# Row sums by 32 x 32 turns on VectorE, GpSimd without rounding, and the last unit cut three to one

## The chip, the core and the metric

The kernel runs on one core of a Trainium2 chip. Its engines are TensorE (PE; PEld is its weight load), VectorE (DVE), ScalarE (ACT), GpSimd (POOL) and SyncE (SP), which issues every DMA. The metric is the device time of one launch in microseconds (us); lower is better.

## What is computed

```python
deg = jnp.sum(adj_matrix, axis=1)                # adj is 4096 x 4096
dinv = (deg + 1.0) ** (-0.5)
aug = dinv[:, None] * (adj_matrix + jnp.eye(n)) * dinv[None, :]
y = jax.nn.relu(aug @ x @ weight)                # x is 4096 x 256, weight 256 x 256
out = _layernorm(x + y, axis=-1)                 # all in float32
```

The kernel drops the left dinv and puts its inverse into the residual and the epsilon. A column tile of adj (128 columns) can be multiplied only once the row sum of the same 128 nodes is known, since x is scaled by their dinv.

## The kernel before

**The product.** TensorE needs adj with its columns on partitions. So each block of adj is loaded turned ("raw", the tensor `in_at`), and the plain one ("nat", `in_nat`) is loaded besides, for the row sums alone. A float32 product is made of three fp32r products: raw is split into `hi` (a rounding copy, L509 on ScalarE, L487 on GpSimd) and `lo` = raw - hi (L648, VectorE), and the scaled x into y_hi (L540, ScalarE) and y_lo (L707, VectorE). L936, L937 and L940 are the three matmuls, 128 x 512 each.

**Units.** A unit is 128 x 2048 of raw, 1 MiB, and 24 matmuls: four places i (512 rows of the result each), two halves c of the 256 features, three products. Units 0 to 47 are wide: half the rows against one column tile, in eight passes that alternate between HIGHER (rows 2048 and up) and LOWER. Units 48 to 63 are row units: four column tiles against 512 rows, two units for a row block. After each row block come the product with the weight (`turn`, L991 to L993), the residual, and the layernorm. At the end of a pass the eight PSUM banks `z` are added into `zacc` (`spill`, L733), and the next pass may write a bank only when it has been spilled. The column tiles 0 to 3 come first in units 0, 1, 4, 5; then tile 4 in unit 8 and 5 in 9, tiles 6 to 8 in units 12 to 14.

**Buffers.** raw has four slots, hi and lo two. `load_raw` of unit n waits for lo of unit n - 4; hi of unit n waits for the matmuls of unit n - 2. nat has nine places.

**Row sums.** Each nat piece is summed by ScalarE (L528, an accumulating copy) or VectorE (L680) into a column of `natsum`. `degrees` (L697), a root on ScalarE (L533), and four small operations of `refine` (L684 to L688) give dinv. For row blocks 6 and 7 the part of the sums over column tiles 6 to 23 is taken from the turned blocks: VectorE adds the raw units up in `colsum` (L665), and `sum_degrees` on TensorE (L904) sums over partitions by matmuls with a column of ones, ahead of unit 42; `take_degrees` (L715) copies the result.

**GpSimd** adds the identity on the diagonal blocks (L478) and rounds the second half of units 2 to 24 (`POOLED`, L487).

**The last unit** (`multiply_last`, L976 to L978) is worked in two row halves of 256 columns. The matmuls of the weight product of the first half (`turn_last`, L1004, plain fp32) stand between those of the second. After the very last product the residual, the statistics, the root and the normalisation of the last tiles follow one by one.

**The order.** Each wide unit has eight steps of a common count `now` (four for each half; units 0 and 1 have sixteen). Unit n from 2 on begins at step 32 + 8 (n - 2), and its halves are rounded at its fourth and eighth step. The tables (`SUM_AT`, `ROOT_AT`, `HIGH_AT`, `COLUMNS_AT` and so on) say at which step an engine does each small work; `LOAD_AFTER` and `XS_AFTER` say after which raw transfer SyncE issues a nat or x transfer. Every engine works strictly in this order.

Of the kernel before, what the change touches and what calls it, by code (L numbers as in the profile page):

```python
# [53 lines left out]
SUMMED_BLOCKS = (6, 7)  # L54
DEGREES_AT = OPENS[-1]


SUMS = (4, 6)
SUMMED_TILES = (6, 24)
# [17 lines left out]
for tile in range(2, 24):  # L77
    NATS += [(tile, 1, 0, 0, 2048), (tile, 1, 1, 0, 2048)]
for tile in range(24, 32, 2):
    NATS += [(tile, 2, 0, 0, SUMMED_TILES[0] * P), (tile, 2, 1, SUMMED_TILES[1] * P - R, 2048)]  # L80
# [970 lines left out]
```

## Time and profile before

| | |
|---|---|
| three timed runs | 407.25, 405.11, 407.19 us; median 407.19 |
| the profiled execution | 404.56 us, of it a span of 402.8 |
| granted TensorE clock, mean | 0.991 |
| PE busy | 388.2 us, 96% |
| DVE, ACT, POOL busy | 300.2, 267.9, 57.9 us |
| DMA | 137.97 MB, mean 343 GB/s |

A busy PE tells little by itself, since matmuls overlap: a record of a 128 x 512 matmul lasts 390 ns, but the next begins 227 ns after it. What counts is the distance of their starts, and the idle times. DMA moves about 420 GB/s in nearly every slice to 260 us, and under half of that in the row units.

### The profile page before, as it was taken

What the parts mean: (1) busy time and instruction counts of PE and PEld (TensorE: products, weight loads), DVE (VectorE), ACT (ScalarE), POOL (GpSimd) and SP (SyncE); (2) the same over time, 40 slices, a digit from 0 to 9 for tenths busy, and PEclk for the clock granted to TensorE, in tenths of its full rate; (3) what the DMA queues carried; (4) which work ended last, traced back from release to release, by engine and by line L of the source; (5) the groups of instructions that cost most, each with busy time, mean ns of one, the idle gap of its engine ahead of it and who ended that gap; (6) DMA issues with size and microseconds to landing.
All of it is one profiled execution on the core that took longest, in us unless ns stands there. A gap on an engine that the chain in (4) does not pass through costs nothing.

```text
span 402.8 us, 5222 instructions
## 1 busy us (share of the span) xinstructions
PE 388.2 (96%) x1830; PEld 325.0 (81%) x1830; DVE 300.2 (75%) x519; ACT 267.9 (67%) x381; POOL 57.9 (14%) x61
## 2 busy tenths in 40 slices
PE   8899699999999999999999999999999999999992
PEld 8678588888887888888888888888888888888891
DVE  2789866977878984648797679558568788878874
ACT  4765574756587287968879968897664576458522
POOL 0034123223233541000021020000000002020000
PEclk9999899999999999999999999999999999999997
DMA  8999999999999999999999999999993353557112
GB/s 300 423 420 418 421 417 421 421 417 421 421 420 416 419 419 424 417 418 422 417 424 421 412 413 405 412 408 391 395 347 144 128 186 117 199 166 245 59 55 104
DMA packets 30090, 137.97 MB, mean 343 GB/s; under 512 B 2544, under 2 KB 2544, under 8 KB 18416
## 3 DMA queue, kind: packets, MB, share of 16 engines
q1 hardware_dynamic: 30064, 137.64, 85.5%
q8 instruction: 15, 0.25, 0.2%
q14 instruction: 11, 0.09, 0.1%
HBM read 133.43 MB, written 4.19 MB: 342 GB/s over the span
## 4 chain that ended last, share of the span: by engine, by line
PE 87%; DMA 7%; DVE 3%; SPq 1%; ACT 1%; issue 1%; ACTq 0%; DVEq 0%
PE z L936 26%; PE z L937 26%; PE z L940 26%; DMA early<-in_nat 4%; DMA raw<-in_at 3%; PE z L993 2%; PE z L992 2%; PE z L991 2%; DVE lo L648 1%; PE z L1004 1%; SPq L417 1%; DVE natsum L680 1%; PE z L978 0%; PE z L977 0%; PE z L976 0%
## 5 line engine op out<-in xcount | busy, mean ns | idle before, releaser
L648 DVE TENSOR_TENSOR lo<-raw,hi 128x1024 fp32r<-128x1024 f32 (+1 forms) x132 | 157.8, 1209 | 48.8 <-ACT hi L509 46.5
L509 ACT ACTIVATE hi<-raw 128x1024 fp32r<-128x1024 f32 (+1 forms) x109 | 110.0, 1022 | 39.1 <-POOL raw L478 18.4
L936 PE MATMUL z<-hi,y_soon 128*128 128x512 f32 x256 | 101.1, 395 | 5.2 <-ACT y_soon L540 3.3
L937 PE MATMUL z<-lo,y_soon 128*128 128x512 f32 x256 | 100.4, 392 | 0.0
L940 PE MATMUL z<-hi,y_soon 128*128 128x512 f32 x256 | 100.3, 392 | 0.0
L936 PE MATMUL z<-hi,y_late 128*128 128x512 f32 x248 | 96.7, 390 | 0.0
L937 PE MATMUL z<-lo,y_late 128*128 128x512 f32 x248 | 96.6, 389 | 0.0
L940 PE MATMUL z<-hi,y_late 128*128 128x512 f32 x248 | 96.5, 389 | 0.0
L528 ACT ACTIVATE natx<-natx 128x2048 f32<-128x2048 f32 (+3 forms) x44 | 64.6, 1469 | 7.1 <-DMA natx<-in_nat 7.0
L936 PEld LDWEIGHTS z<-hi,y_soon 128*128 128x128 f32 x256 | 48.3, 189 | 17.5 <-DVE lo L648 4.1
L478 POOL TENSOR_TENSOR raw<-raw,ident 128x128 f32<-128x128 f32 x32 | 23.7, 748 | 242.2 <-DMA raw<-in_at 242.2
L940 PEld LDWEIGHTS z<-hi,y_soon 128*128 128x128 f32 x256 | 48.5, 189 | 10.8 <-DVE y_soon L707 0.4
L937 PEld LDWEIGHTS z<-lo,y_soon 128*128 128x128 f32 x256 | 48.5, 189 | 9.9
L940 PEld LDWEIGHTS z<-hi,y_late 128*128 128x128 f32 x248 | 46.5, 188 | 9.7
L936 PEld LDWEIGHTS z<-hi,y_late 128*128 128x128 f32 x248 | 46.6, 188 | 9.5
L937 PEld LDWEIGHTS z<-lo,y_late 128*128 128x128 f32 x248 | 46.6, 188 | 9.4
L528 ACT ACTIVATE early<-early 128x2048 f32<-128x2048 f32 (+1 forms) x20 | 34.8, 1742 | 16.3 <-DMA early<-in_nat 16.3
L487 POOL CAST hi<-raw 128x1024 fp32r<-128x1024 f32 x23 | 33.6, 1460 | 61.6 <-PE z L940 53.4
L733 DVE TENSOR_TENSOR zacc<-zacc,z 128x512 f32<-128x512 f32 x40 | 25.5, 684 | 2.0 <-PE z L940 2.0
L533 ACT ACTIVATE root<-var 128x4 f32<-128x4 f32 x8 | 1.7, 207 | 35.2 <-DVE var L801 35.2
L665 DVE TENSOR_TENSOR colsum<-colsum,raw 128x1024 f32<-128x1024 f32 x16 | 20.0, 1253 | 0.0
L782 DVE SCALAR_TENSOR_TENSOR natx<-z,natx 128x256 f32<-128x256 f32 x32 | 12.1, 419 | 7.8 <-PE z L993 7.0
(67 smaller groups left out, 307.1 us busy)
## 6 DMA issues: line engine op xcount, KB each, us to landing
raw<-in_at SPq DMA_DIRECT2D x62, 1024.0 KB, 11.6
natx<-in_nat SPq DMA_DIRECT2D x29, 1024.0 KB, 13.4
early<-in_nat SPq DMA_DIRECT2D x20, 1024.0 KB, 14.3
xs<-in_x SPq DMA_DIRECT2D x16, 256.0 KB, 13.0
natx<-in_x SPq DMA_DIRECT2D x8, 512.0 KB, 10.7
out<-natx SPq DMA_DIRECT2D x7, 512.0 KB, 5.4
natx<-in_nat SPq DMA_DIRECT2D x4, 768.0 KB, 10.9
natx<-in_nat SPq DMA_DIRECT2D x4, 512.0 KB, 4.9
```

Source lines behind the costliest of these rows:

```text
L478: last = nc.gpsimd.tensor_tensor(a, a, ident[:, :], ALU.add)
L487: nc.gpsimd.tensor_copy(split_at(hi, n, HALF, HALF), raw_at(n, HALF, HALF)).then_inc(hi_pooled, 1)
L509: nc.scalar.activation(split_at(hi, n, h * size, size), raw_at(n, h * size, size), ACT.Copy).then_inc(hi_ready, 1)
L528: last = nc.scalar.activation(own, own, ACT.Copy, accum_out=natsum[:, t + i, col:col + 1])
L648: nc.vector.tensor_tensor(split_at(lo, n, h * size, size), raw_at(n, h * size, size), split_at(hi_f, n, h * size, size), ALU.subtract).the ...
L665: nc.vector.tensor_tensor(colsum[:, :], colsum[:, :], raw_at(n, col, size), ALU.add).then_inc(summed, 1)
L733: nc.vector.tensor_tensor(to, to, z[s][c][:, :], ALU.add).then_inc(spilled_v, 1)
L782: last = nc.vector.scalar_tensor_tensor(out=xe[:, t, :], in0=product(e, t), scalar=0.0, in1=xe[:, t, :], op0=ALU.max, op1=ALU.add)
L936: nc.tensor.matmul(z[s][c][:, :], y_hi, hi[:, a:a + RB], start=opens, stop=False)
L937: nc.tensor.matmul(z[s][c][:, :], y_hi, lo[:, a:a + RB], start=False, stop=False)
L940: done = nc.tensor.matmul(z[s][c][:, :], y_lo, hi[:, a:a + RB], start=False, stop=closes)
L991: nc.tensor.matmul(product(e, t), z_hi, w_hi, start=(c == 0), stop=False)
```

## The change

1. `POOLED` is empty: ScalarE makes all of `hi`.
2. A second group of column sums: row blocks 2 and 3 (tiles 8 to 15) take the sum over column tiles 0 to 3 from units 2 to 5. Their first nat piece becomes 1536 columns instead of 2048. As before, `load_raw` waits until a slot has been summed, and now for units 2 to 5 too.
3. The sum over partitions is no longer TensorE's. `take_degrees(i)` turns 32 x 32 squares of `colsum` on VectorE, reduces each over its 32, and copies the partial sums into four columns of `natsum` by 16 copies of 32 x 8. It is done at step 88 and at step 354. Unit 42 takes its four places in the plain order.
4. The last unit is cut into three row tiles and one: matmuls of 384 columns and then of 128.
5. All tables of the order are new.

```diff
--- before.py
+++ after.py
@@ -51,12 +51,11 @@
-SUMMED_BLOCKS = (6, 7)
-DEGREES_AT = OPENS[-1]
-SUMS = (4, 6)
-SUMMED_TILES = (6, 24)
+COLUMN_SUMS = [((2, 3), LOWER, 0, 4), ((6, 7), HIGHER, 6, 24)]
+SUMMED_UNITS = [[n for n in range(W0) if WIDE[n][0] == half and a <= WIDE[n][1] < b] for _, half, a, b in COLUMN_SUMS]
+SUMMED_SIZE = 2 * RB
+Q = 32
@@ -75,9 +74,9 @@
 for tile in range(2, 24):
-    NATS += [(tile, 1, 0, 0, 2048), (tile, 1, 1, 0, 2048)]
+    NATS += [(tile, 1, 0, COLUMN_SUMS[0][3] * P if tile // TB in COLUMN_SUMS[0][0] else 0, 2048), (tile, 1, 1, 0, 2048)]
@@ -137,15 +136,15 @@
-POOLED = range(2, 25)
+POOLED = ()
 TRANSFERS = [(0, 0), (0, 1), (1, 0), (1, 1)] + [(n, None) for n in range(2, UNITS)]
-LOAD_AFTER = [0, 1, 1, 4, 5, 7, 7, 8, 9, 10, 10, 13, 13, 13, 13, 15, 15, 18, 18, 19, 20, 20, 21, 21, 21, 24, 24, 26,
+LOAD_AFTER = [0, 2, 2, 5, 6, 6, 7, 8, 9, 10, 11, 13, 13, 13, 13, 16, 16, 17, 17, 18, 18, 19, 19, 20, 21, 22, 24, 26,
...
@@ -154,26 +153,26 @@
-SUM_AT = [0, 1, 1, 10, 19, 19, 36, 50, 60, 60, 70, 83, 88, 91, 101, 102, 109, 109, 126, 129, 141, 150, 150, 162, 174,
+SUM_AT = [0, 1, 3, 14, 20, 20, 49, 55, 56, 66, 72, 77, 90, 93, 108, 109, 111, 113, 132, 133, 139, 152, 152, 152, 158,
...
-COLUMN_UNITS = [n for n in range(W0) if pass_of(n) in SUMS and n != OPENS[SUMS[0]]]
+COLUMN_UNITS = [n for units in SUMMED_UNITS for n in units[1:]]
...
-COLUMNS_AT = [155, 164, 176, 176, 185, 204, 277, 289, 297, 307, 310, 314, 327, 331, 333, 347, 353]
-DEGREES_STEP = 367
+COLUMNS_AT = [45, 64, 71, 152, 160, 170, 175, 186, 190, 278, 283, 284, 292, 301, 316, 322, 326, 334, 341, 350]
+PARTIAL_AT = [88, 354]
@@ -287,19 +286,16 @@
         HALVES = [(0, TB // 2), (TB // 2, TB)]
+        LAST_TILES = [(0, TB - 1), (TB - 1, TB)]
...
-        def order(n):
-            return [1, 2, 3, 0] if n == DEGREES_AT else [0, 1, 2, 3]
+        SUMMED = {n: i + 1 for i, n in enumerate(COLUMN_UNITS)}
+        SUMMED.update({units[0]: SUMMED[units[1]] for units in SUMMED_UNITS})
@@ -383,11 +379,8 @@
                     sp.wait_ge(lo_ready, split_done(m, 3))
-                    if m < W0:
-                        need = SUMMED[m + 1] if m == SUM_START else SUMMED[m]
-                        if need:
-                            sp.wait_ge(summed, need)
+                    if m in SUMMED:
+                        sp.wait_ge(summed, SUMMED[m])
@@ -638,9 +634,7 @@
-            for k in range(SUMMED_BLOCKS[0]):
-                last = nc.vector.memset(natsum[:, k * TB:(k + 1) * TB, SUM_COLS - 1:SUM_COLS], 1.0)
-            last.then_inc(consts, 1)
+            nc.vector.memset(natsum[:, :, SUM_COLS - 1:SUM_COLS], 1.0).then_inc(consts, 1)
@@ -708,12 +703,21 @@
-            def take_degrees():
-                dve.wait_ge(deg_summed, 1)
-                a, b = SUMMED_BLOCKS[0] * TB, (SUMMED_BLOCKS[-1] + 1) * TB
-                link(nc.vector.tensor_scalar(natsum[:, a:b, SUM_COLS - 1], z[0][0][:, 0:b - a], 1.0, None, ALU.add))
-                nc.vector.sem_inc(deg_read, 1)
+            def take_degrees(i):
+                blocks = COLUMN_SUMS[i][0]
+                a, b = blocks[0] * TB, (blocks[-1] + 1) * TB
+                dve.wait_ge(summed, SUMMED[SUMMED_UNITS[i][-1]])
+                link(nc.vector.transpose(colturn[:, :], colsum[:, :]))
+                link(nc.vector.tensor_reduce(colpart[:, :], colturn[:, :].rearrange("p (b r) -> p b r", r=Q), AX.X,
+                                             ALU.add))
+                parts = colpart[:, :].rearrange("p (t j) -> p t j", j=P // Q)
+                for j in range(P // Q):
+                    for g in range(P // Q):
+                        last = nc.vector.tensor_copy(natsum[j * Q:(j + 1) * Q, a:b, SUM_COLS - 2 - g],
+                                                     parts[g * Q:(g + 1) * Q, :, j])
+                link(last)
@@ -744,7 +748,7 @@
             def add_last(h, c):
-                a, b = HALVES[h]
+                a, b = LAST_TILES[h]
@@ -820,8 +824,8 @@
-                if now == DEGREES_STEP:
-                    take_degrees()
+                for i in at_step(PARTIAL_AT, now):
+                    take_degrees(i)
@@ -866,14 +870,14 @@
-            residual(last, *HALVES[0])
+            residual(last, *LAST_TILES[0])
             statistics(last, *HALVES[0])
             add_last(1, 1)
-            aggregate(last, *HALVES[0])
-            for t in range(*HALVES[1]):
-                residual(last, t, t + 1)
-                statistics(last, t, t + 1)
-                aggregate(last, t, t + 1)
+            statistics(last, HALVES[0][1], LAST_TILES[0][1])
+            aggregate(last, *LAST_TILES[0])
+            residual(last, *LAST_TILES[1])
+            statistics(last, *LAST_TILES[1])
+            aggregate(last, *LAST_TILES[1])
             variance(last)
@@ -896,18 +900,9 @@
-            def sum_degrees():
-                freed(pass_of(DEGREES_AT) - 1, 0, 0)
-                pe.wait_ge(summed, SUMMED[W0 - 1])
-                for i in range(len(SUMMED_BLOCKS) * TB):
-                    last = nc.tensor.matmul(z[0][0][:, i:i + 1], colsum[:, i * P:(i + 1) * P], ones[:, :],
-                                            start=True, stop=True)
-                last.then_inc(deg_summed, 1)
@@ -953,7 +943,7 @@
                 n, s = LAST, (1, ROWBLOCKS - 1)[r]
-                a, b = HALVES[r]
+                a, b = LAST_TILES[r]
@@ -996,7 +986,7 @@
             def turn_last(h, c):
-                a, b = HALVES[h]
+                a, b = LAST_TILES[h]
@@ -1008,8 +998,6 @@
             for n in range(W0):
-                if n == DEGREES_AT:
-                    sum_degrees()
                 multiply(n)
```

The first place is VectorE where dinv of column tile 3 is made, ahead of unit 5. Before:

```order
L680 TENSOR_REDUCE natsum<-early 128x1
L648 TENSOR_TENSOR lo<-raw,hi 128x1024
L680 TENSOR_REDUCE natsum<-early 128x1
L697 TENSOR_REDUCE deg<-natsum 128x1
L684 RECIPROCAL inv<-root 128x1
L685 SCALAR_TENSOR_TENSOR tmp<-inv 128x1
L687 TENSOR_TENSOR tmp<-tmp,deg 128x1
L688 SCALAR_TENSOR_TENSOR dinv<-tmp,inv 128x1
L707 SCALAR_TENSOR_TENSOR y_soon<-xs,dinv,y_soon 128x256
```

And after:

```order
L675 TENSOR_REDUCE natsum<-early 128x1 x2
L692 TENSOR_REDUCE deg<-natsum 128x1
L679 RECIPROCAL inv<-root 128x1
L680 SCALAR_TENSOR_TENSOR tmp<-inv 128x1
L682 TENSOR_TENSOR tmp<-tmp,deg 128x1
L683 SCALAR_TENSOR_TENSOR dinv<-tmp,inv 128x1
L642 TENSOR_TENSOR lo<-raw,hi 128x1024
L702 SCALAR_TENSOR_TENSOR y_soon<-xs,dinv,y_soon 128x256
L642 TENSOR_TENSOR lo<-raw,hi 128x1024
L660 TENSOR_TENSOR colsum<-colsum,raw 128x1024
```

The first half of lo of unit 5 has moved from ahead of dinv to behind it, and a column sum, for which `load_raw` of unit 8 waits, stands behind the second half.

The second place is VectorE after the change at step 88, between lo of unit 8 and lo of unit 9; dinv there is that of column tile 5.

```order
L702 SCALAR_TENSOR_TENSOR y_soon<-xs,dinv,y_soon 128x256
L642 TENSOR_TENSOR lo<-raw,hi 128x1024
L712 STREAM_TRANSPOSE colturn<-colsum 128x1024
L713 TENSOR_REDUCE colpart<-colturn 128x32
L718 COPY natsum<-colpart 32x8 x16
L692 TENSOR_REDUCE deg<-natsum 128x1
L679 RECIPROCAL inv<-root 128x1
L680 SCALAR_TENSOR_TENSOR tmp<-inv 128x1
L682 TENSOR_TENSOR tmp<-tmp,deg 128x1
L683 SCALAR_TENSOR_TENSOR dinv<-tmp,inv 128x1
L642 TENSOR_TENSOR lo<-raw,hi 128x1024
```

Before, nothing like the three rows L712 to L718 stood between two lo.

The third place is VectorE around the end of unit 41. Before (z00 to z31 are the PSUM banks, place and half):

```order
L648 TENSOR_TENSOR lo<-raw,hi 128x1024 x2
L665 TENSOR_TENSOR colsum<-colsum,raw 128x1024
L733 TENSOR_TENSOR zacc<-zacc,z00 128x512
L733 TENSOR_TENSOR zacc<-zacc,z01 128x512
L733 TENSOR_TENSOR zacc<-zacc,z10 128x512
L733 TENSOR_TENSOR zacc<-zacc,z11 128x512
L648 TENSOR_TENSOR lo<-raw,hi 128x1024 x2
```

And after:

```order
L660 TENSOR_TENSOR colsum<-colsum,raw 128x1024
L642 TENSOR_TENSOR lo<-raw,hi 128x1024
L712 STREAM_TRANSPOSE colturn<-colsum 128x1024
L713 TENSOR_REDUCE colpart<-colturn 128x32
L718 COPY natsum<-colpart 32x8 x16
L642 TENSOR_TENSOR lo<-raw,hi 128x1024
L737 TENSOR_TENSOR zacc<-zacc,z00 128x512
L737 TENSOR_TENSOR zacc<-zacc,z01 128x512
L642 TENSOR_TENSOR lo<-raw,hi 128x1024
L737 TENSOR_TENSOR zacc<-zacc,z10 128x512
L737 TENSOR_TENSOR zacc<-zacc,z11 128x512
```

The turn, the reduction and the 16 copies now stand between lo of unit 41 and lo of unit 42, ahead of the spill of the first bank.

## Rows read from the trace of the kernel before

**Rows 1.** Windows of 20 us: busy us (count) of PE, PEld, DVE, ACT, POOL; clock, DMA.

```profile
60.00:80.00 20.00, 20.00 (x90) 16.57 (x89) 16.64 (x25) 12.11 (x16) 4.99 (x6) 1.00 1.01 420
260.00:280.00 20.00, 20.00 (x89) 16.54 (x89) 12.80 (x28) 17.86 (x33) 0.00 (x0) 1.00 1.03 401
```

**Rows 2.** Waits of PE: us in total, times, longest.

```profile
PE z L936 <- ACT y_soon L540: 3.3, 1, 3.3
```

**Rows 3.** Timeline of PE, from unit 5: start, us, ..., idle before.

```profile
45.49 0.47 PE L936 MATMUL z<-hi,y_soon 128*128 128x512 f32 x1 [3.28 <-ACT y_soon L540]
...
47.02 0.61 PE L936 MATMUL z<-hi,y_soon 128*128 128x512 f32 x1
...
50.42 0.41 PE L940 MATMUL z<-hi,y_soon 128*128 128x512 f32 x1
```

**Rows 4.** Timelines of ACT, POOL and DVE ahead of unit 5.

```profile
41.16 1.06 ACT L528 ACTIVATE early<-early 128x1024 f32<-128x1024 f32 x1 [1.34 <-DMA early<-in_nat]
...
43.74 1.05 POOL L487 CAST hi<-raw 128x1024 fp32r<-128x1024 f32 x1 [4.76 <-DMA raw<-in_at]
...
43.92 0.88 DVE L688 SCALAR_TENSOR_TENSOR dinv<-tmp,inv 128x1 f32<-128x1 f32 x1
```

**Rows 5.** Timeline of SP's queue: nat of tile 3; raw of unit 8.

```profile
23.05 1.63 SPq L417 DMA_DIRECT2D early<-in_nat  x2
...
38.11 0.33 SPq L400 DMA_DIRECT2D raw<-in_at  x1
```

**Rows 6.** Groups by line: count, busy us, mean ns, idle before.

```profile
L509 ACT ACTIVATE hi<-raw 128x1024 fp32r<-128x1024 f32 (+1 forms) x109 | 110.0, 1022 | 39.1 <-POOL raw L478 18.4 <-DMA raw<-in_at 13.1 <-PE z L940 6.6
L665 DVE TENSOR_TENSOR colsum<-colsum,raw 128x1024 f32<-128x1024 f32 x16 | 20.0, 1253 | 0.0
L680 DVE TENSOR_REDUCE natsum<-early 128x1 f32<-128x1024 f32 x4 | 4.9, 1216 | 0.7 <-DMA early<-in_nat 0.6
L797 DVE BATCH_NORM_AGGREGATE moments<-stats 128x2 f32<-128x6 f32 x32 | 3.2, 157 | 0.1
```

**Rows 7.** Timeline of ACT: the last sum and y_hi of tile 8.

```profile
90.47 1.91 ACT L528 ACTIVATE natx<-natx 128x2048 f32<-128x2048 f32 x1
...
93.74 0.49 ACT L540 ACTIVATE y_soon<-xs,dinv 128x256 fp32r<-128x256 f32 x1
```

**Rows 8.** Timelines of ACT and DVE around unit 41.

```profile
240.73 3.08 ACT L509 ACTIVATE hi<-raw 128x1024 fp32r<-128x1024 f32 x3 [2.98 <-POOL raw L478]
...
241.83 2.36 DVE L648 TENSOR_TENSOR lo<-raw,hi 128x1024 fp32r<-128x1024 f32 x2 [1.51 <-ACT hi L509]
...
245.24 2.48 DVE L733 TENSOR_TENSOR zacc<-zacc,z 128x512 f32<-128x512 f32 x4
```

**Rows 9.** Timeline of PE ahead of unit 42.

```profile
248.92 1.84 PE L904 MATMUL z<-ones,colsum 128*128 128x1 f32 x16
250.62 0.49 PE L936 MATMUL z<-hi,y_late 128*128 128x512 f32 x1
```

**Rows 10.** Timeline of PE in the last unit.

```profile
385.28 0.28 PE L976 MATMUL z<-hi,y_late 128*128 128x256 f32 x1
...
389.48 0.28 PE L978 MATMUL z<-hi,y_late 128*128 128x256 f32 x1
389.60 1.89 PE L1004 MATMUL z<-ws,zacc 128*128 128x256 f32 x8
391.14 0.47 PE L976 MATMUL z<-hi,y_late 128*128 128x256 f32 x1
...
393.50 0.28 PE L978 MATMUL z<-hi,y_late 128*128 128x256 f32 x1
394.39 1.13 PE L1004 MATMUL z<-ws,zacc 128*128 128x256 f32 x4 [0.61 <-DVE zacc L752]
```

**Rows 11.** Timeline of DVE behind the last product.

```profile
395.23 0.42 DVE L782 SCALAR_TENSOR_TENSOR natx<-z,natx 128x256 f32<-128x256 f32 x1 [0.73 <-PE z L1004]
...
397.50 0.16 DVE L801 TENSOR_TENSOR var<-moments,deps 128x4 f32<-128x4 f32 x1
```

More of the change, by code:

```diff
@@ L472, in add_identity @@
             def add_identity(n):
-                pool.wait_ge(raw_loaded[n % RAW_SLOTS], raw_count(n))
+                if n == 1 and DIAG[n][-1] < TB // 2:
+                    pool.wait_ge(second_raw, 16)
+                else:
+                    pool.wait_ge(raw_loaded[n % RAW_SLOTS], raw_count(n))
                 for i in DIAG[n]:
@@ L655, in sum_turned @@
             def sum_turned(n):
-                if pass_of(n) not in SUMS or n == SUM_START:
-                    return
-                col, size = SUMMED_BLOCKS[0] % ROWBLOCKS * RB, len(SUMMED_BLOCKS) * RB
-                if n == SUM_START + 1:
-                    nc.vector.tensor_tensor(colsum[:, :], raw_at(n - 1, col, size), raw_at(n, col, size),
-                                            ALU.add).then_inc(summed, 1)
-                else:
-                    dve.wait_ge(summed, SUMMED[n] - 1)
-                    nc.vector.tensor_tensor(colsum[:, :], colsum[:, :], raw_at(n, col, size),
-                                            ALU.add).then_inc(summed, 1)
+                for (blocks, _, _, _), units in zip(COLUMN_SUMS, SUMMED_UNITS):
+                    if n not in units:
+                        continue
+                    col = blocks[0] % ROWBLOCKS * RB
+                    if n == units[1]:
+                        nc.vector.tensor_tensor(colsum[:, :], raw_at(units[0], col, SUMMED_SIZE),
+                                                raw_at(n, col, SUMMED_SIZE), ALU.add).then_inc(summed, 1)
+                    else:
+                        dve.wait_ge(summed, SUMMED[n] - 1)
+                        nc.vector.tensor_tensor(colsum[:, :], colsum[:, :], raw_at(n, col, SUMMED_SIZE),
+                                                ALU.add).then_inc(summed, 1)
             def sum_nat(m):
@@ L786, in statistics @@
             def statistics(e, a=0, b=TB):
-                dve.wait_ge(added, e + 1 + max(a - 1, 0))
+                dve.wait_ge(added, e + 1 + (a == LAST_TILES[1][0]))
                 for t in range(a, b):
@@ L897, in freed @@
                     pe.wait_ge(spilled_v, 2 * ROWBLOCKS + (i - 2) * ROWBLOCKS * CT + s * CT + c + 1)
-            def sum_degrees():
-                freed(pass_of(DEGREES_AT) - 1, 0, 0)
-                pe.wait_ge(summed, SUMMED[W0 - 1])
-                for i in range(len(SUMMED_BLOCKS) * TB):
-                    last = nc.tensor.matmul(z[0][0][:, i:i + 1], colsum[:, i * P:(i + 1) * P], ones[:, :],
-                                            start=True, stop=True)
-                last.then_inc(deg_summed, 1)
             def multiply(n, e=None):
-                for i in order(n):
+                for i in range(TB):
                     k, jt = subtiles(n)[i]
@@ L942, in multiply @@
                             done.then_inc(closed, 1)
-                    if order(n) == [0, 1, 2, 3]:
-                        if i % 2:
-                            done.then_inc(halves_used, 1)
-                    elif i == 0:
-                        done.then_inc(halves_used, 2)
+                    if i % 2:
+                        done.then_inc(halves_used, 1)
                 if e is not None:
```

44 lines of the change are left out of this document (19 added, 25 removed).

## The prediction

> **What bounds the kernel now.** I read the windows first, then what PE waited for, then the timelines at each wait. From unit 5 on PE has no idle time that a view shows: a window of 20 us is 20.00 busy [rows 1], and the longest wait of PE is one of 3.3 us for y_hi [rows 2], ahead of unit 5 at 45.49 [rows 3]. The starts confirm it: from 45.49 to the start of the L904 group at 248.92 [rows 3, 9] there are 37 units of 24 matmuls. Of them eight, from 47.02 to 50.42, stand 0.425 us apart [rows 3], the clock being at its lower level, 1.2 GHz, behind the wait. At the pitch of the others, 0.227, that stretch cost 8 x 0.2 = 1.6 us more. (248.92 - 45.49 - 1.6) / 888 = 0.227 us: one pitch throughout, 5.45 us a unit. So the time is: when unit 5 starts, plus fixed PE work, plus what PE loses after it, plus the tail. Less DMA, or a faster VectorE, is worth nothing by itself.
>
> Unit 5 waits for DMA. The second nat piece of tile 3 is issued at about 23.5 (the second of the pair from 23.05) [rows 5], and ScalarE gets it only at 41.16 [rows 4]: the queue holds 18 us of transfers. From there 4.3 us of sums, root and dinv lead to 45.49.
>
> **The change part by part.** The sum is made against the profiled execution, 404.56 us, span 402.8.
>
> *Unit 5.* The new SP order puts exactly the same transfers ahead of that nat piece, so I leave its landing at 41.1. The first units start later now (ScalarE rounds the first quarter of unit 0 ahead of the first root, and nat of tiles 1 and 2 come behind a raw transfer that they preceded): by my count unit 1 about 1.2 us later, unit 4 at about 37.3. All of this ends in the wait for tile 3, whose 3.3 us [rows 2] are its cover; it would cost something only from a delay of 3.3 us on. Behind the landing: dinv's last small operation took 0.88 us beside GpSimd's rounding, which began 0.18 us earlier [rows 4], against 0.157 for a small operation [rows 6]. Without rounding that gives back 0.7. But lo of the first half of unit 5 now stands behind dinv: 1.2 us, where y_hi and its handover took 0.65. Net -0.3: unit 5 at about 45.2.
>
> *The clock.* PE's pause ahead of unit 5 shrinks from 3.3 us to about 2.4 (late start, earlier end). Behind 3.3 us the clock fell. At 2.4 us no row tells; bounds: 0 and -1.6. I take -1.6, as the shorter pause leaves PE busy for most of the time on both sides.
>
> *Rounding by ScalarE.* 23 halves of 1.02 us (mean 1022 ns [rows 6]) are 23.5 us more on ScalarE in units 2 to 24, about 3.8 per 20 us. At 60 to 80 it was busy 12.1 of 20, so 16. At 260 to 280, where GpSimd rounds nothing, it was busy 17.9 and PE 20.00 [rows 1]. Hidden: 0.
>
> *Column sums of blocks 2 and 3.* 8 pieces lose 0.25 MiB each, 2 MiB, at 420 GB/s [rows 1] 5 us of DMA: nothing directly. Three column sums of 1.25 us [rows 6] are added to VectorE. The raw slots of units 3 to 5 are released later: raw of unit 8, issued at 38.11 [rows 5], must now wait for a column sum behind lo of unit 5, about 48.3. Queued behind it on SP are nat of tile 5 and all later raw. At that moment 3.4 us of earlier transfers are still on the way (18.75 MiB by 51.7, counted from 14.5 MiB at 41.1 and 2.5 us per MiB), so DMA doesn't run dry: 0. If it did, it would cost the gap.
>
> *The sum over partitions.* PE loses the L904 group: 250.62 - 248.92 = 1.70 us on the path [rows 9]. VectorE gets, twice, a turn, a reduction and 16 copies. No row shows a turn; the nearest with 1024 columns take 1.22 to 1.25 us [rows 6], and I take 1.25 (bounds 0.6 and 2.5). The reduction is like L680, 1.22 [rows 6]. A copy of 8 columns is like L797's 157 ns; with handover 0.17 (bounds 0.1 and 0.3), 16 are 2.7. Together 5.2 us, bounds 3.4 and 8.5, in which VectorE makes no lo.
>
> The Trainium skill, page "VectorE: DVE Perf Modes", section "Two Vector instructions with no wait between them", states that an instruction whose start quadrant differs from the last one's waits until all earlier ones have finished. The 16 copies change quadrants each time, so by it they cannot overlap; no run here shows it yet. Were they to overlap, the block would be 1 us shorter.
>
> First block (step 88). PE would start unit 9 at 45.2 + 4 x 5.45 = 67.0. lo of unit 8 needs the matmuls of unit 6 (done at 56.1), then hi, y of tile 4 and lo: it ends near 60.5. The block ends near 65.7. Behind it come the degree, root and dinv of tile 5 (1.3 us, all small) and only then the first half of lo of unit 9, 1.2: 68.2. I take a stall of 1.0, bounds 0 and 4.
>
> Second block (step 354). PE would be at unit 42 at 248.0 (45.2 + 201.8 + 1.0). Before, raw of unit 41 came late: ScalarE began hi at 240.73, having waited for it, and lo ended at 244.2 [rows 8]. With 5 us less DMA it is bound by the matmuls of unit 39 instead (237.1): lo ends at 239.3, the block at 244.5, lo of unit 42 at 245.7, and the spill of the first place (four take 2.48 [rows 8], so two 1.24) at 247.0: in time by 1. The later places are borderline: +0.2, bounds 0 and 5.
>
> *The tail.* 256 columns have a pitch of (389.48 - 385.28) / 35 = 0.120 [rows 10], 512 have 0.227; 384 columns I put at 0.1735. 24 of them: +1.28. For 128 columns the weight load may bind: the L904 matmuls, of one column, stand 0.106 apart [rows 9]. 24 x (0.106 - 0.120) = -0.33. Bounds: the line through 512 and 256 gives 0.067 (-1.3); the pitch of plain fp32, two such passes, 0.21 (+2.2). The weight product of the first part has 12 records instead of 8: a record of L1004 takes 0.19, (391.14 - 389.60) / 8 [rows 10]: +0.77; the next has 2 less, -0.35. The last matmul thus ends 1.37 later (before: 393.50 + 0.28). Behind it one tile instead of two: a round of residual, statistics and aggregation less, (397.50 - 395.23) / 2 = 1.13 [rows 11], and an addition half as wide, -0.14. Sum +0.1, bounds -0.9 and +2.6.
>
> In a sentence by itself: the Trainium skill, page "TensorE: Matmul & The Clock Gate", section "Back-to-back issue gap", gives about 81 ns for a stream of weight load and matmul at 128 columns; by it the term were 24 x (0.081 - 0.120) = -0.94, and the tail -0.5.
>
> Sum: -0.3 - 1.6 + 1.0 - 1.7 + 0.2 + 0.1 = -2.3 us, 402.3 for an execution like the profiled one. The median of the timed runs lies 2.6 above it; from 407.19 the sum gives 404.9. One of these runs lies at 405.11, so part of that median is chance. I take 404.6.
>
> **The rivals.**
>
> *Nothing to be told (405.2 to 409.2).* The clock falls all the same, or the chain to tile 8 becomes a new wait: its last sum began at 90.47 and y_hi at 93.74 [rows 7]. Its nat now comes behind one raw transfer more, net 1.9 us later, while PE wants unit 14 at about 94.3 + 1.0. With -0.3 + 0 + 1.5 (first block or tile 8) - 1.7 + 0.5 + 0.3 = +0.3 the time is 404.9 from the profiled execution and 407.5 from the median; I say 406.5. For it: three of my terms are estimates of about 1 us; against it: the 1.70 us of PE work go for certain.
>
> *Slower, by VectorE's second block.* It decides if lo of unit 41 ends later than 8 us ahead of unit 42. If raw 41 comes as before, lo ends at 244.2 [rows 8], the block at 249.4, lo of unit 42 at 250.6, the first spill at 251.8: PE stands 3.8 us. With a turn of 2.5 us both blocks grow by 1.25 and both stalls with them: 3.8 + 2.5 more. 404.9 - 0.2 + 3.8 to 6.3 = 408.5 to 411; I say 409.8. For it: in the trace that margin is 4.7 us (248.92 - 244.2). Against it: DMA has 5 us less to bring by then.
>
> *More than forecast.* The first block costs nothing: -2.3 - 1.0 = -3.3, which is 401.3 from the profiled execution and 403.9 from the median, in the middle 402.6. For it: VectorE loses the delays beside GpSimd everywhere, so that lo of unit 8 may end earlier than I count. Against it: 15 to 17 of 20 us are taken there already [rows 1].
>
> **How the numbers follow.** 0.5% of 407.19 is 2.0 us, about what a measurement of this kernel can tell from no change; the bounds are 405.2 and 409.2. Forecast 0.48 (of it 0.40 below 405.2, 0.08 above), nothing to be told 0.22, slower by the blocks 0.18 (all but 0.02 of it above 409.2, counting other stalls of that size), more than forecast 0.12. Faster 0.52, same 0.32, slower 0.16. The forecast's own range is 402.8 to 406.2; the range for 8 in 10 is 401.8 to 409.2.
>
> **What would show it.** Right: no L904 and no pause at unit 42; unit 5 near 45.2 and matmuls at 0.227 from there; hi of units 2 to 24 on ScalarE with PE idle nowhere but ahead of unit 9; each block near 5.2 us; var of the last unit as far behind unit 42 as before. Wrong: matmuls of 128 columns far from 0.106; PE waiting for lo or a spill at unit 42 for over 1 us; raw or nat landing late because SP waits for a column sum with an empty queue; y_hi of tile 8 waited for.

## The result, and the profile after

| | before | after |
|---|---|---|
| median of 11 timed runs each (lowest to highest) | 404.78 us (404.43 to 407.25) | 402.67 us (402.47 to 403.63) |
| span of the profiled execution | 402.8 us | 400.3 us |
| granted clock, mean | 0.991 | 0.993 |
| PE, DVE, ACT, POOL busy | 388.2, 300.2, 267.9, 57.9 us | 386.6, 307.1, 284.1, 28.2 us |
| DMA | 137.97 MB | 135.85 MB |

The ratio of after to before is 0.9941, 95% interval 0.9925 to 0.9956: faster by 2.1 us in the medians, 2.5 us in the spans of the two profiled executions. (A span leaves out what lies ahead of the first instruction and behind the last; with it these two executions took 404.56 and 402.76 us, and the median span of the changed kernel's 11 runs is 400.7. So of the 2.5 some tenths are the choice of the execution.) The three runs of before that were shown ahead of the prediction are among the 11; two of them lie near the upper end of what this kernel does. The forecast of 404.6 stands on that median of 407.19; the difference forecast for the profiled execution, -2.3, is the one to compare. Measured, 402.67 lies 0.1 us below the forecast's own range of 402.8 to 406.2 and inside the wider one of 401.8 to 409.2: the median of the kernel before had been taken 2.4 us too high.

The windows of after, to be set beside [rows 1] (columns as there), show VectorE and ScalarE fuller at 60 to 80 us, GpSimd down from 4.99 to 2.42, and PE no longer at 20.00 (before, it was at 20.00 in both windows):

```profile
60.00:80.00 20.00, 19.90 (x88) 15.94 (x87) 18.47 (x43) 15.83 (x19) 2.42 (x3) 1.00 1.01 421
240.00:260.00 20.00, 19.78 (x88) 16.05 (x87) 18.27 (x38) 15.62 (x25) 0.00 (x0) 1.00 1.02 413
```

The waits of PE, to be set beside [rows 2]: the one of 3.3 us is gone. The new 3.3 is a sum over three places, of which 1.1 and 1.7 us are the starts of units 0 and 1.

```profile
PE z L929 <- DVE lo L642: 3.3, 3, 1.7
PE z L929 <- ACT y_soon L536: 1.5, 1, 1.5
PE z L929 <- DVE zacc L737: 0.2, 1, 0.2
```

PE's timeline, for [rows 3, 9 and 10]: starts of units 1, 4 and 5, unit 9 (67.41), the second place of unit 42 (249.30), then the last unit, 384 columns, 128 columns, and the weight products.

```profile
20.84 0.48 PE L929 MATMUL z<-hi,y_soon 128*128 128x512 f32 x1 [1.71 <-DVE lo L642]
38.95 0.47 PE L929 MATMUL z<-hi,y_soon 128*128 128x512 f32 x1 [1.45 <-ACT y_soon L536]
45.27 0.50 PE L929 MATMUL z<-hi,y_soon 128*128 128x512 f32 x1 [0.54 <-DVE lo L642]
...
67.41 0.50 PE L929 MATMUL z<-hi,y_soon 128*128 128x512 f32 x1
...
249.30 0.47 PE L929 MATMUL z<-hi,y_late 128*128 128x512 f32 x1 [0.22 <-DVE zacc L737]
...
382.57 0.34 PE L966 MATMUL z<-hi,y_late 128*128 128x384 f32 x1
...
386.91 0.27 PE L968 MATMUL z<-hi,y_late 128*128 128x128 f32 x1
...
388.03 2.80 PE L994 MATMUL z<-ws,zacc 128*128 128x256 f32 x12
...
392.27 0.28 PE L968 MATMUL z<-hi,y_late 128*128 128x128 f32 x1
```

The pause ahead of unit 5 has fallen apart into one of 1.45 us ahead of unit 4 and one of 0.54 us, and no matmul behind them stands 0.425 us apart. The windows from 47.0 to 50.4 us, before and then after, give the granted clock: 0.50 is the lower level, 1.2 GHz, and 1.00 the upper, 2.4 GHz.

```profile
47.00:50.40 3.40, 3.40 (x9) 2.65 (x8) 3.17 (x5) 2.68 (x4) 0.00 (x0) 0.50 1.01 422
47.00:50.40 3.40, 3.40 (x17) 2.82 (x16) 3.40 (x5) 3.40 (x6) 0.00 (x0) 1.00 1.05 417
```

What sets unit 5 after the change is another chain than before. ScalarE's and VectorE's timelines show it: y_hi of tile 2 waits for its x, behind it come lo of unit 4, then VectorE's two halves of the sum of tile 3 and its degree. None of the last three waits for a transfer any more.

```profile
38.30 0.51 ACT L536 ACTIVATE y_soon<-xs,dinv 128x256 fp32r<-128x256 f32 x1 [1.99 <-DMA xs<-in_x]
39.32 1.22 DVE L642 TENSOR_TENSOR lo<-raw,hi 128x1024 fp32r<-128x1024 f32 x1
40.46 2.34 DVE L675 TENSOR_REDUCE natsum<-early 128x1 f32<-128x1024 f32 x2
42.90 0.16 DVE L692 TENSOR_REDUCE deg<-natsum 128x1 f32<-128x7 f32 x1
```

VectorE's two new blocks stand in its timeline like this, the first ahead of unit 9, the second ahead of unit 42 (for [rows 8]); the last row is var of the last unit, for [rows 11]:

```profile
59.34 1.24 DVE L712 STREAM_TRANSPOSE colturn<-colsum 128x1024 f32<-128x1024 f32 x1
60.61 1.22 DVE L713 TENSOR_REDUCE colpart<-colturn 128x32 f32<-128x1024 f32 x1
61.87 3.15 DVE L718 COPY natsum<-colpart 32x8 f32<-32x8 f32 x16
65.05 0.16 DVE L692 TENSOR_REDUCE deg<-natsum 128x1 f32<-128x7 f32 x1
66.14 1.22 DVE L642 TENSOR_TENSOR lo<-raw,hi 128x1024 fp32r<-128x1024 f32 x1
...
239.57 1.24 DVE L712 STREAM_TRANSPOSE colturn<-colsum 128x1024 f32<-128x1024 f32 x1
...
242.10 2.86 DVE L718 COPY natsum<-colpart 32x8 f32<-32x8 f32 x16
245.00 1.23 DVE L642 TENSOR_TENSOR lo<-raw,hi 128x1024 fp32r<-128x1024 f32 x1
...
395.00 0.16 DVE L805 TENSOR_TENSOR var<-moments,deps 128x4 f32<-128x4 f32 x1
```

From the turn to the next work they take 65.05 - 59.34 = 5.7 and 245.00 - 239.57 = 5.4 us. PE loses 0.26 us behind the first (the gap between the starts around 67.41 is 0.49 instead of 0.23) and 0.38 behind the second.

The balance of the two traces, before to after: unit 5 starts 0.22 earlier; the eight slow matmuls are gone, -1.6; unit 9 +0.26; the L904 group -1.70; unit 42 +0.38; the last unit from its first matmul to var 12.43 instead of 12.22, +0.21. Sum -2.7; the spans say -2.5, and the rest lies in places of about 0.1 us. That this balance isn't yet an explanation, one of the experiments will show.

### The profile page after: what moved, and what is told of

The parts are those of the page before. It is cut to its first block, busy times and chain, and to the rows that moved or that the text cites. A ratio compares the mean times of both kernels' runs of the same rounds, so it can differ in the third digit from the quotient of the medians.

```text
span 400.3 us, 5211 instructions
## 1 busy us (share of the span) xinstructions
PE 386.6 (97%) x1814; PEld 322.8 (81%) x1814; DVE 307.1 (77%) x552; ACT 284.1 (71%) x404; POOL 28.2 (7%) x38
## 2 busy tenths in 40 slices
DMA packets 30088, 135.85 MB, mean 339 GB/s; under 512 B 2544, under 2 KB 2544, under 8 KB 19440
## 4 chain that ended last, share of the span: by engine, by line
PE 62%; DMA 14%; DVE 13%; ACT 5%; issue 3%; SPq 1%; POOL 1%; ACTq 0%; DVEq 0%
PE z L929 18%; PE z L933 18%; PE z L930 18%; DMA raw<-in_at 7%; DVE lo L642 6%; DMA xs<-in_x 3%; DMA zacc<-in_nat 3%; ACT natx L524 2%; ACT hi L505 2%; PE z L983 2%; PE z L982 2%; PE z L981 2%; DVE natsum L718 1%; DVE colsum L660 1%; PE z L994 1%
## 5 line engine op out<-in xcount | busy, mean ns | idle before, releaser
L505 ACT ACTIVATE hi<-raw 128x1024 fp32r<-128x1024 f32 (+1 forms) x132 | 133.0, 1024 | 37.9 <-PE z L933 22.0
L524 ACT ACTIVATE natx<-natx 128x2048 f32<-128x2048 f32 (+4 forms) x44 | 62.8, 1429 | 6.1 <-DMA natx<-in_nat 5.8
L474 POOL TENSOR_TENSOR raw<-raw,ident 128x128 f32<-128x128 f32 x32 | 27.5, 865 | 330.9 <-DMA raw<-in_at 330.9
L524 ACT ACTIVATE early<-early 128x2048 f32<-128x2048 f32 (+2 forms) x20 | 33.0, 1650 | 2.7 <-DMA early<-in_nat 2.7
L660 DVE TENSOR_TENSOR colsum<-colsum,raw 128x1024 f32<-128x1024 f32 x18 | 22.5, 1251 | 0.0
L576 ACT ACTIVATE natx<-natx,shift,rstd 128x256 f32<-128x256 f32 x30 | 15.5, 587 | 2.3 <-DVE shift L812 2.3
```

What stands on the lines that cost most here:

```text
L474: last = nc.gpsimd.tensor_tensor(a, a, ident[:, :], ALU.add)
L505: nc.scalar.activation(split_at(hi, n, h * size, size), raw_at(n, h * size, size), ACT.Copy).then_inc(hi_ready, 1)
L524: last = nc.scalar.activation(own, own, ACT.Copy, accum_out=natsum[:, t + i, col:col + 1])
L576: nc.scalar.activation(xslot(e)[:, t, :], xslot(e)[:, t, :], ACT.Identity, bias=shift[:, e % 2, t:t + 1], scale=rstd[:, e % 2, t:t + 1]).t ...
L660: nc.vector.tensor_tensor(colsum[:, :], colsum[:, :], raw_at(n, col, SUMMED_SIZE), ALU.add).then_inc(summed, 1)
```

## The experiments

Beside each group of experiments the kernel before ran on the same chip; its medians were 404.76 to 404.95 us. "Ratio" is to it, with the 95% interval. Unit 5 doesn't start at the same time in every execution (in three profiles of the changed kernel at 45.27, 45.58 and 46.00), so two profiles are best compared from the start of unit 5 to the end: 357.3 us in the kernel before, and 355.0, 354.7 and 354.6 in those three.

The changed kernel itself ran twice more:

> The changed kernel once more, beside the kernels of this call: 0.992 to 0.996 of the kernel before. Unit 5 starts within 1 us of 45.3, and no matmul from there on is at the lower clock.

Measured: 403.07 us, ratio 0.9951 (0.9935 to 0.9967), span 400.3.

> The changed kernel unchanged once more, beside the one with the matmuls of the second group of sums on TensorE, to compare the two on one chip. Both theories: span near 400.3 and ratio near 0.995.

Measured: 402.62 us, ratio 0.9939 (0.9915 to 0.9963), span 400.6. The gain is there each time.

### The partition sums of the second group on TensorE again

```diff
-PARTIAL_AT = [88, 354]
+PARTIAL_AT = [88, 367]
...
+                if n == OPENS[-1]:
+                    sum_degrees()
                 multiply(n)
```

> The changed kernel with one part undone: the partition sums of blocks 6 and 7 are taken by TensorE again (the eight matmuls with the column of ones ahead of unit 42, that unit in the block order 1, 2, 3, 0, VectorE adding 1 and copying at step 367; the degree of tile 24 at step 374 instead of 365). Everything else, the block of blocks 2 and 3 too, is as changed. Theory (the work taken off TensorE is on the path and is worth its own duration): TensorE gets 1.70 us back between units 41 and 42 and loses no 0.38 us wait for the spill there, since VectorE is free of its block for 5.4 us: net +1.3 us, span near 401.6, ratio to the kernel before near 0.9975. Rival (the group runs where TensorE has slack, or its removal is given back by VectorE's block later on): the same time as the changed kernel, span near 400.3, ratio near 0.995. A third: the matmuls wait for the last column sum or for the freed place and cost more than 1.7: span above 402.

Measured: 404.04 us, ratio 0.9968 (0.9953 to 0.9983), 1.4 us above the changed kernel beside it. Its PE timeline ahead of unit 42:

```profile
248.56 1.84 PE L916 MATMUL z<-ones,colsum 128*128 128x1 f32 x16
250.26 0.49 PE L948 MATMUL z<-hi,y_late 128*128 128x512 f32 x1
```

The group takes 1.70 us again and no spill is waited for. The span of 402.6 (the median of the 12 is 402.2) looks like the third theory, but nothing waited here: unit 5 began at 46.51, 0.5 us later than in the profile beside it, and from there to the end it is 356.1 against 354.6 us, 1.5 more. The rival is refuted: this work was on the path, and its removal is kept.

### The kernel before with the pause ahead of unit 5 filled

```diff
+                if n == 4:
+                    for _ in range(12):
+                        nc.tensor.matmul(z[0][0][:, :], y(0, 0, 0, P), y_soon[:, 0, :, :].rearrange("p a r -> p (a r)"),
+                                         start=False, stop=False)
```

> The kernel before, with one thing added: behind unit 4 TensorE makes 12 more matmuls of 128 x 512 (y_hi of tile 0 against y of tile 0, added into the first bank, so the result is not the reference's). They take 12 x 0.227 = 2.7 of the 3.3 us in which TensorE stood there [rows 2, 3] and keep nothing waiting. Theory of the forecast (the clock's fall behind that pause costs 8 x 0.2 = 1.6 us, and this is lost for good): the clock doesn't fall, unit 5 still starts at 45.5, unit 42's group begins 1.6 us earlier than in the kernel before (248.92), at 247.3, span 401.2, ratio 0.996. Rival (of 57 timed runs of the kernel before 11 had a mean granted clock of 0.994 or more, which leaves no room for that fall, and their median span was 402.9 us, the same as that of the 30 runs at 0.988 to 0.990): TensorE gains 1.6 us behind unit 5 and gives it back later in new waits for raw or nat, since the transfers of that order are as late as before; span 402.8, ratio 1.000.

Measured: 404.5 us, span 402.6, ratio 0.998 (0.996 to 1.0). The interval alone leaves room for either theory, but not the spans: its 12 runs have 402.5 to 403.1, none near 401.2, and from unit 5 to the end it is 357.4 us against 357.3 in the kernel before. PE's timeline, from the end of unit 4:

```profile
42.31 2.88 PE L950 MATMUL z<-y_soon 128*128 128x512 f32 x12
45.21 0.47 PE L936 MATMUL z<-hi,y_soon 128*128 128x512 f32 x1
...
116.84 0.47 PE L936 MATMUL z<-hi,y_soon 128*128 128x512 f32 x1 [0.24 <-ACT y_soon L540]
...
118.03 0.50 PE L940 MATMUL z<-hi,y_soon 128*128 128x512 f32 x1 [0.49 <-DVE y_soon L707]
...
248.77 1.84 PE L904 MATMUL z<-ones,colsum 128*128 128x1 f32 x16
```

The clock stayed at its upper level (2.4 GHz; granted 1.00 from 47.0 to 50.4), no matmul behind the pause stands 0.425 us apart, and unit 5 began 0.28 us earlier. By unit 42 only 248.92 - 248.77 = 0.15 of the 1.9 us is left. Most of it went at units 17 and 18; unit 18 is the first that multiplies tile 9, whose y is made together with that of tile 10. From 113.17 on there are starts 0.41, 0.34, 0.63, 0.89 and 0.34 apart instead of 0.227, 1.5 us in all. The timelines of ScalarE and VectorE tell what was late: the last piece of nat of tile 10, which VectorE's degree waits for, with lo of the second half of unit 17 behind the degree; and y_hi, which stood behind the hi of the first half of unit 19, and that waited for raw.

```profile
110.19 1.92 ACT L528 ACTIVATE early<-early 128x2048 f32<-128x2048 f32 x1 [1.99 <-DMA early<-in_nat]
...
115.24 1.06 ACT L509 ACTIVATE hi<-raw 128x1024 fp32r<-128x1024 f32 x1 [2.00 <-DMA raw<-in_at]
116.20 0.89 ACT L540 ACTIVATE y_soon<-xs,dinv 128x256 fp32r<-128x256 f32 x2
```

```profile
112.23 0.17 DVE L697 TENSOR_REDUCE deg<-natsum 128x2 f32<-128x14 f32 x1 [2.77 <-ACT early L528]
```

In the changed kernel that sum and y_hi come 5.3 and 2.04 us earlier, with no wait of PE there; the hi ahead of y_hi is that of the first half of unit 18:

```profile
104.88 1.90 ACT L524 ACTIVATE early<-early 128x2048 f32<-128x2048 f32 x1
...
113.20 1.06 ACT L505 ACTIVATE hi<-raw 128x1024 fp32r<-128x1024 f32 x1 [0.51 <-DMA raw<-in_at]
114.16 0.89 ACT L536 ACTIVATE y_soon<-xs,dinv 128x256 fp32r<-128x256 f32 x2
```

So the rival holds. In the old order the slow clock cost nothing that counted: a second limit lay right behind it. What moved this second limit is above all the new order. Its tables issue that piece of nat behind raw of unit 16 instead of unit 18, and make y_hi of tiles 9 and 10 at step 166, ahead of unit 19's rounding, instead of 172. The smaller transfers help: without them, but in the new order (the next experiment), the same sum begins at 106.72, still 3.5 us earlier than here. The old order with the smaller transfers alone, or with these two entries alone, was not run.

### Without the group of row blocks 2 and 3

```diff
-COLUMN_SUMS = [((2, 3), LOWER, 0, 4), ((6, 7), HIGHER, 6, 24)]
+COLUMN_SUMS = [((6, 7), HIGHER, 6, 24)]
-COLUMNS_AT = [45, 64, 71, 152, ...]
+COLUMNS_AT = [152, ...]
-PARTIAL_AT = [88, 354]
+PARTIAL_AT = [354]
```

> The changed kernel without the second group of column sums: blocks 2 and 3 take all their sums from nat pieces of 2048 columns, VectorE makes three column sums and one block less, DMA brings 2 MiB more. Theory (the 2 MiB are what lets raw of unit 41 come early enough for the second block): no wait at unit 9 (-0.3 us), but raw of unit 41 lands later, lo of unit 41 ends up to 5 us later than 239.6, and PE stands ahead of unit 42 for 1 to 4 us, with the clock falling behind it: 1 to 5 us slower than the changed kernel. Rival: the 2 MiB matter nowhere, since PE is fed anyway; then it is as fast or 0.3 us faster.

Measured: 407.24 us, ratio 1.005 (1.0029 to 1.0072), span 405.1: slower than before, and 4.2 us slower than the changed kernel beside it. The place was not the expected one: PE doesn't wait ahead of unit 42. Its timeline has six waits for lo at other places, 2.85 us together (idle before in the bracket; the three longest are shown). All starts between units 5 and 42 that are further apart than 0.27 us lose 5.2 us together, against 0.7 in the changed kernel.

```profile
124.58 0.50 PE L929 MATMUL z<-hi,y_soon 128*128 128x512 f32 x1 [0.52 <-DVE lo L642]
...
158.81 0.50 PE L929 MATMUL z<-hi,y_soon 128*128 128x512 f32 x1 [0.86 <-DVE lo L642]
...
170.89 0.50 PE L929 MATMUL z<-hi,y_soon 128*128 128x512 f32 x1 [0.88 <-DVE lo L642]
```

In ScalarE's timeline transfers are waited for a little ahead of each of these. So it is ahead of 158.81, where hi stands behind this sum:

```profile
154.55 1.92 ACT L524 ACTIVATE natx<-natx 128x2048 f32<-128x2048 f32 x1 [1.57 <-DMA natx<-in_nat]
```

2 MiB more of DMA are 5 us at 420 GB/s, and 4.2 of them appear in the time. The changed kernel stands with DMA nearly as late as PE. Three things change here besides: VectorE has some 9 us less to do (three column sums of 1.25 and a block of 5.7), ScalarE's sums of those pieces are 1.90 instead of 1.48 us, and the order tables are those made for the smaller pieces. The first can't slow it; the other two aren't told apart from the transfers.

### The same sum on VectorE, in the old order

```diff
-DEGREES_STEP = 367
+DEGREES_STEP = 354      # take_degrees as in the changed kernel, sum_degrees gone
```

> The kernel before with one part changed: the sum over partitions of blocks 6 and 7 by turn, reduction and 16 copies on VectorE at step 354 in place of the matmuls with ones. All tables and the 2 MiB of DMA stay as before. Theory of the slower rival: raw of unit 41 still lands only near 240.7, lo of unit 41 ends near 244.2, then 5.5 us of block; unit 42 waits for lo and the spill, but here the spill of the first places stands right behind the block and lo of unit 42 behind it: first lo at about 253.4, PE stands 4 us or more, and with the 1.7 us gone the kernel is 2 to 3 us slower than before. Other theory: VectorE catches up (the block hides) and the kernel is 1.5 to 1.7 us faster than before.

Measured: 410.03 us, ratio 1.0127 (1.0112 to 1.0142). VectorE's timeline, then PE's:

```profile
244.14 1.25 DVE L717 STREAM_TRANSPOSE colturn<-colsum 128x1024 f32<-128x1024 f32 x1
...
246.68 2.87 DVE L723 COPY natsum<-colpart 32x8 f32<-32x8 f32 x16
249.58 2.48 DVE L742 TENSOR_TENSOR zacc<-zacc,z 128x512 f32<-128x512 f32 x4
251.98 2.35 DVE L648 TENSOR_TENSOR lo<-raw,hi 128x1024 fp32r<-128x1024 f32 x2
```

```profile
253.25 0.79 PE L943 MATMUL z<-hi,y_late 128*128 128x512 f32 x1 [4.13 <-DVE lo L648]
```

This is the slower rival of the forecast (block to 249.4, PE standing 3.8 us) at its place and nearly in those two numbers. The time came out worse than expected, 5.1 us slower than before and not 2 to 3. Not counted in that were the clock's fall behind the pause (one start 0.59 and six 0.425 us apart instead of 0.227, 1.6 us) and some 0.7 us more in small waits at 117 and 129 us. With lo of unit 41 ending at 242.9, nearly as late as before (244.2), the move of work from TensorE to VectorE loses. In the changed kernel it ended at 239.66, and the move wins. Not all of the difference is the input: here four spills (2.48 us) stand between the block and the first lo of unit 42, and in the changed kernel that lo comes first.

### The first block three units later

```diff
-PARTIAL_AT = [88, 354]
+PARTIAL_AT = [112, 354]
```

> The changed kernel with VectorE's first block at step 112 in place of 88 (the column sums of blocks 2 and 3 are needed from step 129 on). Theory: unit 9 no longer waits (0.26 us) for lo behind the block, and PE takes the block elsewhere: -0.3 us, unless it delays lo of unit 12, for which VectorE then has the same 8 us; the sum is within 0.5 us of the changed kernel. Rival: y and lo of tiles 6 to 8 have less slack than tile 5, and the kernel is 1 us or more slower.

Measured: 406.02 us, ratio 1.0025 (1.0014 to 1.0037). Unit 9 has no wait, but PE's and VectorE's timelines show a larger one behind the moved block, and what VectorE does where it was:

```profile
86.55 0.79 PE L929 MATMUL z<-hi,y_soon 128*128 128x512 f32 x1 [2.31 <-DVE lo L642]
```

```profile
64.09 0.16 DVE L692 TENSOR_REDUCE deg<-natsum 128x1 f32<-128x7 f32 x1 [4.08 <-ACT early L524]
```

At step 88 the block fills 4.1 us in which VectorE would only wait for nat of tile 5. That is why 5.7 us of work cost PE 0.26 there.

### GpSimd rounds again

```diff
-POOLED = ()
+POOLED = range(2, 25)
```

> The changed kernel with GpSimd rounding the second halves of units 2 to 24 again, all orders new. Theory: rounding by ScalarE is hidden, and what GpSimd costs is the delay of VectorE's operations beside it. They stretch dinv of tile 3 or lo of unit 5 by up to 0.7 us, and the stretch of VectorE's small copies (16 of 0.17) in the first block makes PE wait longer ahead of unit 9: +0.3 to +1.5 us against the changed kernel. Rival: ScalarE's added 23.5 us are what makes y_hi and lo late ahead of units 4, 5 and 9; then this kernel is faster by up to 1 us, and the pauses of PE there shrink.

Measured: 406.56 us, ratio 1.0032 (1.0012 to 1.0052), span 404.8. GpSimd's and VectorE's timelines have operations that lie beside each other:

```profile
52.60 1.23 POOL L483 CAST hi<-raw 128x1024 fp32r<-128x1024 f32 x1 [5.68 <-PE z L933]
...
68.94 1.04 POOL L483 CAST hi<-raw 128x1024 fp32r<-128x1024 f32 x1 [2.85 <-PE z L933]
```

```profile
52.85 2.06 DVE L642 TENSOR_TENSOR lo<-raw,hi 128x1024 fp32r<-128x1024 f32 x1
...
68.98 1.01 DVE L683 SCALAR_TENSOR_TENSOR dinv<-tmp,inv 128x1 f32<-128x1 f32 x1
```

lo takes 2.06 us instead of 1.22, a small operation 1.01 instead of 0.16. Four such cases add 3.1 us to VectorE's chain before unit 9, which began at 71.18 behind a wait of 2.31, 3.77 us later than in the changed kernel. Of that, 0.79 was there at unit 5 already (46.06 against 45.27), as in other profiles with ScalarE's rounding, so 3.0 us belong to these four. Behind the wait six starts are 0.425 us apart. In the new order ScalarE's rounding is worth almost 4 us in the medians (3.6 against the kernel of the next section, which ran beside it).

### The last unit in halves

```diff
-        LAST_TILES = [(0, TB - 1), (TB - 1, TB)]
+        LAST_TILES = HALVES
```

> The changed kernel with the last unit cut two tiles and two again; all else stays. In the two profiles the tail moved from multiply_last's start to its last matmul by +1.48 us (8.22 to 9.70) and from there to var by -1.27 (4.00 to 2.73). So by my theory the cut three to one costs 0.2 us, and this kernel is 0.2 us faster than the changed one, with matmuls of 256 columns 0.12 us apart. Rival: the cut is worth something (the last round of 1.13 us shorter), and this kernel is about 1 us slower.

Measured: 402.98 us (402.31 to 404.21), ratio 0.9957 (0.9942 to 0.9972). From the first matmul of the last unit to var it takes 395.65 - 383.43 = 12.22 us against 12.43. The trace says that the cut three to one costs 0.2 us; the timed runs can't tell the two apart.

### Earlier loads for tiles 2 and 3

The first asks for x of tiles 2 and 3 one raw transfer earlier, the second also for the last nat piece of tile 3 and of tile 5, with ScalarE's small work of tile 3 moved up.

```diff
-XS_AFTER = [7, 9, ...]
+XS_AFTER = [6, 9, ...]
```

> The changed kernel with the second x transfer ahead of raw of unit 5 instead of behind it (only XS_AFTER's first entry, 6 for 7). In the changed kernel y_hi of tile 2 waits 2.0 us for that transfer, and unit 4 starts at 38.95. Here unit 4 starts near 37.4, which gives nothing, since unit 5 still waits for nat of tile 3: it starts at 45.3, after one pause of 2.1 us in place of 1.45 and 0.54. Theory: the gain of 1.6 us hung on short pauses; if the clock now falls, this kernel is up to 1.6 us slower than the changed one, in some of its executions or all. Rival: with a pause of 2.1 us the clock stays, and it is within 0.3 us. Second rival: an earlier unit 4 is worth something, 1.5 us faster.

Measured: 402.74 us, ratio 0.9942 (0.9919 to 0.9964): no difference. Unit 4 began at 39.59 with a wait of 1.25 us; it didn't come to 37.4. y_hi of tile 2 no longer waited for x, but for dinv: the last sum of tile 2 began at 36.89 instead of 35.07, of which 0.85 was there at unit 1 already.

```diff
-LOAD_AFTER = [0, 2, 2, 5, 6, 6, 7, 8, 9, 10, 11, ...]
+LOAD_AFTER = [0, 2, 2, 5, 6, 6, 6, 8, 9, 10, 10, ...]
```

> The changed kernel with four transfers and works moved: x of tiles 2 and 3 and the last nat piece of tile 3 ahead of raw of unit 5, the last nat piece of tile 5 ahead of raw of unit 9, and ScalarE's sum, root and y_hi of tile 3 ahead of its rounding for unit 5. Theory (the landing of these pieces is what sets unit 5 and unit 9): unit 5 starts near 44.3 instead of 45.3, unit 9 near 66.6 instead of 67.4, and the kernel is 0.5 to 1.0 us faster than the changed one. Rival: VectorE's first block sets unit 9 and not the landing; then unit 5 starts earlier but unit 9 at 67.4 again, and nothing is won.

Measured: 404.19 us, ratio 0.9976 (0.9955 to 0.9997): about 1.1 us slower than the changed kernel beside it, so this theory fell. PE's timeline:

```profile
46.72 0.50 PE L929 MATMUL z<-hi,y_soon 128*128 128x512 f32 x1 [2.14 <-DVE lo L642]
```

The piece was there early, but VectorE's part of the sum stood behind lo of unit 4, and hi of unit 5 now stood behind y_hi on ScalarE: the order on the two engines set unit 5, and the clock fell behind the pause (seven starts 0.425 us apart, 1.4 us). Even so the time from unit 5 to the end is only 355.3 us against 354.7 beside it, since the small waits at units 9 and 42 are gone.

## Why the prediction was right, and where only by luck

- **Unit 5**, -0.3: -0.22, in good part by luck. dinv's last operation took 0.16 instead of 0.88 us, and lo behind it 1.22, as forecast. But the start of that chain was wrong. I left the landing of nat of tile 3 at 41.1 and called unit 4's delay covered by the 3.3 us. In the changed kernel VectorE sums that piece from 40.46 on without a wait for DMA, right behind lo of unit 4, and this stands behind y_hi of tile 2, which waited for x. The degree of tile 3 came at 42.90, against 42.91 before, from another cause. Unit 4 was forecast at 37.3 and came at 38.95: I had counted nat alone. Asking for x earlier gained nothing, as the sums of tile 2 and the order on VectorE lay right behind it.
- **The clock**, -1.6: the eight slow matmuls are gone, as forecast, for a pause that was split rather than shortened to 2.4. But the reasoning that they cost 1.6 us for good was wrong, as was the sentence that less DMA is worth nothing by itself. The filled pause shows that without the slow matmuls the kernel before ends at the same time. The windows at 20.00 busy hid this: a limit without any slack left shows no idle time. I should have asked of each hi and y when it was made and when PE wanted it.
- **The column sums of blocks 2 and 3**, 0: taken out of the changed kernel, in its order, they are worth 4.2 us, twice the whole gain. So the two terms can't be added up one by one: the clock's is kept only where the new order and the smaller transfers have moved the limits behind it. That the sum still came to -2.3 is luck as far as these two terms go; forecast and result agree, but they aren't evidence for my way of counting.
- **Rounding by ScalarE**, 0 and -0.7 at unit 5: hidden on ScalarE, as forecast. That GpSimd's casts delay VectorE was priced at one place only; the run with GpSimd rounding puts it at 3.0 us between units 5 and 9 in the new order.
- **L904**, -1.7: shown by the run that puts it back (1.4 us in the medians, with the 0.38 at unit 42 saved).
- **The blocks**, 5.2 us: 5.7 and 5.4. The turn took 1.24 (taken 1.25), the reduction 1.22, the sixteen copies 3.15, one of them of 0.45, and 2.86 (taken 2.7). These stand 0.18 us from start to start and one lasts 0.166: they didn't overlap, while two lo in a row, of 1.22 each, take 2.36. Here the Trainium skill, page "VectorE: DVE Perf Modes", section "Two Vector instructions with no wait between them", agrees with the trace.
- **First block**, +1.0: +0.26, since it began at 59.3, not 60.5; lo of unit 8 had been counted too late. **Second**, +0.2: +0.38; lo of unit 41 ended at 239.66 against 239.3. That it would have cost more with a later lo of unit 41 is shown by the old order, where the slower rival came true, in part by its order of the spills.
- **The tail**, +0.1: +0.21. 384 columns: (386.56 - 382.57) / 23 = 0.1735, as taken. The last matmul came 1.48 later (1.37), and what is behind it 1.27 shorter (1.27). 128 columns have 0.111 (taken 0.106): (387.91 - 386.91) / 9. The figure of 81 ns from the Trainium skill, page "TensorE: Matmul & The Clock Gate", section "Back-to-back issue gap", isn't reached with these fp32r matmuls; the measurement decides.

None of the undone parts gave a version that is measurably faster than the changed kernel; halves in the last unit are the only candidate, at 0.2 us by the trace.

What stays open: how much of the 4.2 us is the transfers, how much ScalarE's longer sums and how much an order that wasn't made anew for them; how much of the room for the clock's 1.6 us is the new order and how much the smaller transfers; and what the clock's fall costs in the new order, since no run has it there with all else equal (with the loads early it cost 1.4 us at its place, of which 0.6 was left at the end).

## What to carry to other kernels

Before a stall is priced, look for what stands right behind it: fill the pause with work that nobody needs, and see whether the end moves. Work moved from the bounding engine to another pays only if the other's input comes early enough: the same move gained 1.4 us here and lost 5 us in the old order. A block of small work is cheapest where its engine waits for a transfer anyway.

## What the runs showed of the hardware

- TensorE's granted clock. Behind pauses of PE of 4.13, 3.28, 2.31 (in two kernels), 2.14 and 1.93 us six to eight starts of matmuls of 512 columns were 0.425 us apart (lower level, 1.2 GHz, granted 0.50 from 47.0 to 50.4 in the kernel before) instead of 0.227; behind pauses of 2.08, 2.03, 1.92, 1.90 us and less none were. The length of the pause alone doesn't decide it near 2 us.
- Operations of VectorE beside a cast of GpSimd (128x1024 to fp32r) lasted 0.65 to 0.85 us longer, small ones too (0.81 to 1.01 instead of 0.16, and 2.06 instead of 1.22).
- The 32 x 32 turn of 128x1024 fp32 on VectorE took 1.24 us, no more than an addition of that size (1.25).
- fp32r matmuls stand 0.227, 0.1735, 0.120 and 0.111 us apart at 512, 384, 256 and 128 columns: below 256 columns there is little left to gain.
